# Moving weight-split work between slots, and the FFN addition ahead of the output addition, in a local-attention stack

### Which function is being tuned?

```python
for i in range(DEPTH):
    x = attn_layer(shift_tokens(x), Wqkv[i], q_scale[i], k_scale[i], Wo[i]) + x
    x = ffn_layer(shift_tokens(x), ln_g[i], ln_b[i], W1[i], b1[i], W2[i], b2[i]) + x

def attn_layer(x, Wqkv, qs, ksc, Wo):
    q, k, v = heads(x @ Wqkv)
    q, k = rotary(l2norm(q) * qs), rotary(l2norm(k) * ksc)
    return merge(local_attention(q, k, v)) @ Wo
...
def ffn_layer(x, g, bln, W1, b1, W2, b2):
    hg = (layernorm(x) * g + bln) @ W1 + b1
    a, gate = jnp.split(hg, 2, -1)
    return a * jax.nn.gelu(gate, approximate=False) @ W2 + b2
```

### What does the change do?

Two things. The six blocks of a layer were handled in pairs: loaded in slots 2, 3, 10, 11, 18, 19 of the layer, high part in 5, 6, 13, 14, 21, 22, low part in 8, 9, 16, 17, 24, 25, and the four rotary tables together with the first four low parts. Now block `b` is loaded in slot `4b`, its high part is made in `4b + 2` and its low part in `4b + 3`; the tables are made in slots 13, 17, 21, 25. In sequence terms GpSimd's low parts move from slots 0 and 1 to slots 3 and 7, and the tables from 0 and 1 to 5 and 1. Second, in the slot of the down projection (slot 1) VectorE's order was add output, square sums, add FFN; now it is square sums, add FFN, add output.

```diff
-LOAD_AT, HIGH_AT, LOW_AT = 2, 5, 8
...
                     if g + 1 < PASSES * DEPTH:
-                        if (b := block_at(m, LOAD_AT)) is not None:
-                            load_block(g + 1, b)
+                        if m >= 0 and m % 4 == 0 and m // 4 < BLOCKS:
+                            load_block(g + 1, m // 4)
...
                     if g + 1 < PASSES * DEPTH:
-                        if (b := block_at(m, LOW_AT)) is not None:
-                            split_low(g + 1, b)
-                        if (b := block_at(m, LOW_AT)) is not None and b < TPS:
-                            rotary_tables(g + 1, b)
+                        if m >= 0 and m % 4 == 3 and m // 4 < BLOCKS:
+                            split_low(g + 1, m // 4)
+                        if m in (13, 17, 21, 25):
+                            rotary_tables(g + 1, (m - 13) // 4)
                     if live(p, n + 2):
                         add_rotated(n + 2)
...
-                    if g + 1 < PASSES * DEPTH and (b := block_at(m, HIGH_AT)) is not None:
-                        split_high(g + 1, b)
+                    if g + 1 < PASSES * DEPTH and m >= 0 and m % 4 == 2 and m // 4 < BLOCKS:
+                        split_high(g + 1, m // 4)
...
                     if live(p, n):
                         row_maxima(n)
                         differences(n)
+                    if (it := ffn_of(p, n, DOWN_AT)) is not None:
+                        if live(p, n + 2):
+                            square_sums(n + 2)
+                        add_ffn(it)
                     if live(p, n - 2):
                         add_output(n - 2)
                     if (it := ffn_of(p, n, GATED_AT)) is not None:
                         hidden(it)
-                    if live(p, n + 2):
+                    if live(p, n + 2) and ffn_of(p, n, DOWN_AT) is None:
                         square_sums(n + 2)
-                    if (it := ffn_of(p, n, DOWN_AT)) is not None:
-                        add_ffn(it)
```

More of the change, by code:

```diff
@@ L271, in staged_for @@
             return it if live(p, n) and n % UPS == at and it < (p + 1) * SEQS * DEPTH else None
-        def block_at(m, first):
-            j, i = divmod(m - first, UPS)
-            return 2 * j + i if i < 2 and 0 <= 2 * j + i < BLOCKS else None
         def layer_slot(p, n):
```

### Where does the old version spend its time?

One profiled execution on the slowest core, in us unless ns is written; L12 is line 12 of the kernel. 1 busy time (PEld: TensorE's weight loads), 2 busy tenths in 40 slices (PEclk: granted clock), 3 DMA queues, 4 the chain that ended last, 5 costly groups with the idle time before them and its releaser, 6 DMA issues.

```text
span 3228.7 us, 150706 instructions
## 1 busy us (share of the span) xinstructions
PE 3081.0 (95%) x63810; PEld 2606.5 (81%) x63810; DVE 2675.7 (83%) x4403; ACT 2365.3 (73%) x4536; POOL 2594.4 (80%) x2894
## 2 busy tenths in 40 slices
PE   5999999999999999999779999999999999999997
PEld 4888888888888888888668888888888888888886
DVE  3888888888888888888458888888888888888883
ACT  3777777777777777777437777777777777777774
POOL 5987888888788888888349878878887888888782
PEclk7999999999999999999879999999999999999998
DMA  2221222222222222222102222222212222221221
GB/s 83 77 61 48 77 62 53 70 67 53 66 70 53 69 61 61 67 66 56 27 24 80 60 54 72 63 53 70 70 51 66 73 54 68 60 62 51 57 53 34
DMA packets 117860, 195.45 MB, mean 61 GB/s; under 512 B 23756, under 2 KB 36552, under 8 KB 117192
## 3 DMA queue, kind: packets, MB, share of 16 engines
q1 hardware_dynamic: 117192, 185.82, 21.5%
HBM read 33.71 MB, written 1.05 MB: 11 GB/s over the span
## 4 chain that ended last, share of the span: by engine, by line
PE 76%; DVE 12%; issue 5%; POOL 4%; ACT 2%; DVEq 0%; DMA 0%; POOLq 0%; ACTq 0%; SPq 0%
PE of_ps L980 9%; PE tr L995 9%; PE s_ps L943 8%; PE tr L956 6%; PE tr L881 4%; PE qk_ps L881 4%; PE of_ps L1045 4%; PE qk_ps L883 4%; PE qk_ps L882 4%; PE tr L908 4%; PE tr L921 4%; DVE ss_floor L734 3%; PE tr L882 2%; PE tr L883 2%; DVE xs_lo L706 2%
## 5 line engine op out<-in xcount | busy, mean ns | idle before, releaser
L429 POOL TENSOR_TENSOR rotated<-rotated 128x1024 f32<-128x1024 f32 x384 | 914.9, 2383 | 23.3 <-DVE rotated L727 23.3
L458 POOL TENSOR_TENSOR rotated<-rotated,rn 128x1024 f32<-128x1024 f32 x384 | 731.1, 1904 | 30.1 <-POOL rn L450 0.2
L435 POOL TENSOR_TENSOR prob<-prob,rden 128x512 f32<-128x512 f32 x384 | 440.5, 1147 | 273.5 <-DVE rden L759 273.3
L537 ACT ACTIVATE sq<-qk_ps 128x1024 f32<-128x1024 f32 x384 | 393.2, 1024 | 261.7 <-PE qk_ps L883 187.9
L721 DVE TENSOR_TENSOR rotated<-qk_ps,rot 128x1024 f32<-128x1024 f32 x384 | 469.1, 1222 | 118.8 <-ACT sq L537 101.0
L727 DVE TENSOR_TENSOR rotated<-qk_ps,rot 128x512 f32<-128x512 f32 x768 | 490.7, 680 | 0.0
L734 DVE TENSOR_REDUCE ss_floor<-sq 128x16 f32<-128x1024 f32 x384 | 464.1, 1209 | 0.4
L583 ACT ACTIVATE pt<-tr 128x512 f32<-128x512 f32 x384 | 230.3, 600 | 253.3 <-PE tr L956 252.8
L995 PE MATMUL tr<-ot,wo 128*128 128x128 f32 x3072 | 407.2, 276 | 0.4 <-issue 0.3
L980 PE MATMUL of_ps<-pt,vs 64*64 64x32 f32 x12288 | 391.0, 222 | 7.9 <-DVE hid L791 2.2
L980 PEld LDWEIGHTS of_ps<-pt,vs 64*64 64x64 f32 x12288 | 325.7, 134 | 78.3 <-issue 48.7
(11 more groups left out here) (136 smaller groups left out, 7044.5 us busy)
## 6 DMA issues: line engine op xcount, KB each, us to landing
vs<-vn SPq DMA_DIRECT2D x384, 192.0 KB, 2.5
vs<-vtail SPq DMA_DIRECT2D x384, 64.0 KB, 2.0
vtail<-vn SPq DMA_DIRECT2D x384, 64.0 KB, 2.1
staging<-layer_wqkv_dram SPq DMA_DIRECT2D x72, 256.0 KB, 3.0
wo<-layer_wo_dram SPq DMA_DIRECT2D x12, 512.0 KB, 3.9
xs<-xa SPq DMA_DIRECT2D x48, 128.0 KB, 2.3
fs<-xa SPq DMA_DIRECT2D x48, 128.0 KB, 2.3
xs<-xa SPq DMA_DIRECT2D x48, 127.8 KB, 2.4
```

The costliest lines, as they stand in the source:

```text
L429: nc.gpsimd.tensor_tensor(rot_c[h], rot_c[h], rot_s[h], ALU.add).then_inc(rot_added, 1)
L435: nc.gpsimd.tensor_tensor(prob[h][:, :, :], prob[h][:, :, :], rden[h][:, :].unsqueeze(2).to_broadcast([P, 2 * PAIRS, KEYS]), ALU.mult).the ...
L458: nc.gpsimd.tensor_tensor(folded, folded, rn[:, :].unsqueeze(2).to_broadcast([P, 2 * UH, DH]), ALU.mult).then_inc(qkn_ready, 1)
```

### What were the times without the change?

| | |
|---|---|
| median of three runs | 3230.46 us (3221.86 to 3231.53) |
| the profiled execution | 3230.46 us |
| its span | 3228.7 us |
| mean granted TensorE clock | 0.981 |
| TensorE matmul (PE) busy | 3081.0 us, 95% |
| VectorE (DVE) busy | 2675.7 us, 83% |
| GpSimd (POOL) busy | 2594.4 us, 80% |
| ScalarE (ACT) busy | 2365.3 us, 73% |
| chain that ended last | PE 76%, DVE 12%, issue 5%, POOL 4%, ACT 2% |
| PE waiting for POOL's `prob` (L956) | 34.8 us, 38 times |
| PE waiting for ACT's `qt` (L881) | 21.6 us, 46 times |

### Did it help?

New time over old: 1.0085, so slower.

The changed kernel takes 3254.02 us (median of four runs, 3252.19 to 3258.28) where the kernel before takes 3227.74 us beside it: a ratio of 1.0085, 95% interval 1.0064 to 1.0105, some 26 us slower. Its profiled execution has a span of 3253.3 us at a mean granted TensorE clock of 0.984 (0.981 before), so the clock doesn't explain the loss. The kernel before was timed anew beside each group of runs (3227.74, 3229.07 and 3226.17 us), so ratios, and not times, are what compares across groups.

The account below looks back on a forecast made before the run. TensorE, 95% busy, was taken to bound the kernel. Reordering +21 us, splits leaving slots 0 and 1 -48 us, their new places +24 us: about -3 us, so 3227 us, range 3192 to 3262 us.

Parts of the forecast that it names:

- The step on the reordering: Slot 1, VectorE's new order: output added 1.3 us later, 0.45 us of it counted, 48 times, +21 us.
- the sum of the moved splits: GpSimd's splits and tables leaving slots 0 and 1: -48 us there, +24 us in the slots they move to.
- What was to be won: Slots 0 and 1 without splits and tables: about 4.4 us per layer, 48 us over 11 layers.
- What was to be lost: Slots 3 and 7 and the moved tables: 3.1 us per layer, +34 us, less 10.
- credit of 10: 10 us taken off the +34 us, for shorter VectorE work beside a quieter GpSimd.
- The false inference: Slot 3: a 1.66 us W1 split leaves the period at 64.03 against 64.06, so a 1.28 us split is nearly free.
- GpSimd's lack of slack in slots 3 to 7: Rival: 66 block splits cost 0.9 us each there, with the reordering about 3263 us; slower overall had chance 0.34.
- the wait for the output would hide wholly: Rival: TensorE's wait for the late output costs nothing, about 3200 us; faster overall had chance 0.40.

### Why was the prediction wrong: the late output cost about what was forecast, the moved splits gave nothing back?

The change makes the kernel 26 us slower (3254.02 against 3227.74 us, ratio 1.0085, interval 1.0064 to 1.0105). The forecast was about no change, 3227 us: 21 us lost by VectorE's new order, 48 us won by taking GpSimd's splits out of slots 0 and 1, 24 us lost again where they go. Of the 29 us between forecast and result some 24 lie in the moved splits, where nothing was won, and some 5 in the new order.

**The main cause is VectorE's output addition, now behind the square sums and the FFN addition in slot 1.** TensorE's query transposes of slot 2 reuse the PSUM tile that it reads. The new order starts the FFN addition 0.2 us earlier and the output addition 2.0 us later. In the trace after, the transposes wait 43.4 us for the output addition, 45 times, about 1 us each; before there was no such wait. With the splits moved but the output added first again, and the FFN addition still early, the kernel took 3230.76 us, 0.10% over the kernel before; with the old order restored entirely, 3229.25 us, 0.02% over it. The new order therefore costs 25 to 27 us on top of the moved splits. The early FFN addition gave nothing back: TensorE's weight loads had waited 15.2 us for it, 0.34 us each time, and with that wait gone TensorE waited in the same slot for ScalarE's query copy.

**The step on the reordering held, with one thing missed.** The forecast was a delay of 1.3 us per sequence, of which 0.45 us remains, 21 us in all. Measured were a wait of 1 us and 25 to 27 us. What it missed is that the cost depends on the other half of the change: the new order alone costs only 15 us (3244.17 against 3229.07 us). With the splits in slots 0 and 1 GpSimd is late in slot 2, and TensorE would have waited there for its product anyway: 30 of its 38 waits for the product fell in that slot, and with the new order none. In total that wait fell from 34.8 to 9.6 us, and the wait for the query copy from 21.6 to 14.5. With the splits moved there is no wait for GpSimd in slot 2 to hide behind, and the late output takes only some 16 us off the query copy's wait (20.6 to 4.6 us): 43 - 16 = 27 us. Moving the splits took away a wait that had hidden the late output. That the time depends on the pair is shown by the runs; that it is this wait is read from the lists of waits.

**The step that failed is the sum of the moved splits: forecast -24 us, measured 0.** With the splits alone moved the kernel took 3229.25 against 3229.07 us (ratio 1.0002, interval 0.9992 to 1.0011).

- What was to be won was read right. VectorE's FFN addition in the last layer, which makes no low parts or tables, shows the floor of a period. Timeline of the kernel before:

```profile
2947.74 0.74 DVE L798 SCALAR_TENSOR_TENSOR xa<-of_ps,vecs,xa 128x512 f32<-128x512 f32 x1
3010.16 0.74 DVE L798 SCALAR_TENSOR_TENSOR xa<-of_ps,vecs,xa 128x512 f32<-128x512 f32 x1
3072.62 0.74 DVE L798 SCALAR_TENSOR_TENSOR xa<-of_ps,vecs,xa 128x512 f32<-128x512 f32 x1
```

  A period of eight slots is 62.4 to 62.5 us there, and 64.0, 64.1, 63.4 and 62.4 us in a layer that makes them: 4.2 us per layer, 46 us in 11 layers.

- What was to be lost was too small. The low parts in slot 7 were counted at 0.5 us each, and that was right: with those 33 alone taken to slot 0 the time fell from 3229.25 to 3214.03 us, 0.46 us each. But the rest, the tables and the W1 split meeting a low part in slot 3, was counted at 1.6 us per layer, 18 us, less a credit of 10. Even with slot 7 free, 15 us are won of the 46, so the rest costs some 31 us. The periods of that kernel (splits moved, slot 7's in slot 0) show where:

```profile
820.72 0.74 DVE L792 SCALAR_TENSOR_TENSOR xa<-of_ps,vecs,xa 128x512 f32<-128x512 f32 x1
883.16 0.74 DVE L792 SCALAR_TENSOR_TENSOR xa<-of_ps,vecs,xa 128x512 f32<-128x512 f32 x1
947.38 0.74 DVE L792 SCALAR_TENSOR_TENSOR xa<-of_ps,vecs,xa 128x512 f32<-128x512 f32 x1
1010.82 0.74 DVE L792 SCALAR_TENSOR_TENSOR xa<-of_ps,vecs,xa 128x512 f32<-128x512 f32 x1
1073.62 0.74 DVE L792 SCALAR_TENSOR_TENSOR xa<-of_ps,vecs,xa 128x512 f32<-128x512 f32 x1
```

  The period from 821 to 883, with one low part in slot 3 and one in slot 0, is at the floor, 62.4 us. That from 883 to 947, with the W1 split, a low part and a table in its slots 3 to 5, lasts 64.2 us, 1.8 over the floor; the next, with a table in slot 1, a low part in 3 and a table in 5, 63.4; the last, with a table in slot 1 only, 62.8.

- The false inference was that a 1.66 us W1 split in slot 3 had not lengthened a period before, so a low part would be nearly free there too. One such operation does fit: in the last layer the W1 split stands alone in slot 3, and that period (3010.16 to 3072.62) is 62.46 us. Two or three in neighbouring slots do not. How little room there is shows in GpSimd's idle time in slots 3, 4 and 5 of a sequence without splits (kernel before, last layer):

```profile
2957.36 0.21 POOL L443 TENSOR_TENSOR residue<-guess 128x16 f32<-128x16 f32 x1 [0.20 <-ACT guess L547]
2964.45 0.22 POOL L443 TENSOR_TENSOR residue<-guess 128x16 f32<-128x16 f32 x1 [0.63 <-ACT guess L547]
2971.84 0.22 POOL L443 TENSOR_TENSOR residue<-guess 128x16 f32<-128x16 f32 x1 [0.94 <-ACT guess L547]
```

  That is 1.8 us in all; slots 6 and 7 leave it no gap, and in slot 0 it idles 7 us. A low part of 1.28 us or a W1 split of 1.66 us fits into the 1.8. The two with a table of 0.74 us make 3.7 us, 1.9 too many, and that period is 1.8 us over the floor. That the sum of the three counts, and not their meeting in one slot, agrees with the run in which, of the kernel with the moved splits, the W1 split alone was moved one slot on: the time stayed the same (3229.01 against 3229.25 us). What each table costs was not tried by itself, and the share of slots 3 to 5 stays argued from periods and gaps.

- The credit of 10 us for shorter VectorE work was wrong: the contention moved. Before, the token low part `xs_lo` in slot 2 was the stretched operation (639 ns at best, 1568 ns in the median); after, it is 871 ns, but `fn_lo`, the low part of the normalised tokens in slot 0, went from 858 to 2092 ns. VectorE's busy time rose by 3 us with the splits alone moved (2675.7 to 2678.9 us), and by 15 us with the whole change. Both operations run long when a large GpSimd operation is under way. The Trainium skill, page "SBUF — State Buffer", section "Who interferes with whom", says that a VectorE instruction with two SBUF inputs contends with a GpSimd instruction that reads SBUF. The trace agrees: `fn_lo` reads two SBUF tiles, and took 2.09 us beside GpSimd's `rotated` sum and 0.85 us when the splits of slot 7 were taken away.

**The rivals.** That GpSimd's lack of slack in slots 3 to 7 alone would make the kernel slower (0.9 us for each low part, 3263 us) did not come: those moves alone were neutral. That the wait for the output would hide wholly did not come either; it did so in part, and only with the splits where they had been.

### What carries over to other kernels?

When an operation is put ahead of others on an in-order engine, ask who waits for the ones pushed back, and not only for the one moved: here the FFN addition, for which TensorE's weight loads waited 0.3 us in each sequence, came 0.2 us earlier, and the addition that frees the transposes' PSUM tile came 2 us later, so that TensorE stood still for 1 us. Two changes to one pipeline don't add up; each removes or creates the slack in which the other hides (15 us alone, 25 to 29 us together with the moved splits), so time them apart and together. And that one extra operation fits a slot for free says nothing of the second one beside it: background work on a nearly full engine belongs where that engine idles (slot 0 here, 15 us faster by moving half of the low parts: 3214.03 us, the fastest kernel of these), not spread evenly.

### What did the runs show of the hardware?

The two VectorE operations on two SBUF inputs looked at here, `fn_lo` and `xs_lo`, run to about half a microsecond past the end of a GpSimd operation that was under way when they began: `fn_lo` began at 942.46 and ended at 944.55 us where GpSimd's sum ended at 943.99, 2.09 us for work that takes 0.70 us at the least. In the traces before and after, all 141 of them that began with 0.2 us or more of a GpSimd operation left ended 0.54 to 0.56 us after it, and those that began beside none took 0.64 to 0.75 us. It goes the other way too: GpSimd's product `prob` took 1.38 to 1.51 us in the 182 cases where it began while one of the two was running, and 1.03 to 1.07 us in the other 586. A delay of GpSimd is thus handed to VectorE without any semaphore between them, and no list of waits shows it; it is seen in the spread of the operation's durations.
